# Routed expert outputs gated by ScalarE on the way out of their bank, added by VectorE in one operation

## What was changed

The scaling by the gate moves from VectorE to ScalarE, which writes the gated tile to a new buffer of two times 512 columns in SBUF. VectorE adds that buffer to x in one operation of 512 columns. The bank is given back to TensorE when ScalarE has read it (`gated`), and not when VectorE has added it. ScalarE's order becomes: SiLU of run r, gating of run r-1, and the gating of a run waits for the add of two runs earlier.

```diff
+        gated_out = sb("gated_out", [128, 2, 512])
...
@@ down_project
-                    pe.wait_ge(routed_added, r - ROUTED_FROM - 2)
+                    pe.wait_ge(gated, r - ROUTED_FROM - 2)
...
             def add_routed(r):
                 b, u = runs[r]
-                dve.wait_ge(gates_made, 1)
-                dve.wait_ge(down_made, r + 1)
+                x = g.x_tok[:, 4 * b:4 * b + 4, :].rearrange("p t d -> p (t d)")
+                dve.wait_ge(gated, r - ROUTED_FROM + 1)
                 dve.wait_ge(shared_added, b + 1)
                 dve.wait_ge(routed_added, r - ROUTED_FROM)
-                for c in range(4):
-                    t = 4 * b + c
-                    i = nc.vector.scalar_tensor_tensor(g.x_tok[:, t, :], Yb(r)[:, tile(c)], m1[:, t, u:u + 1], g.x_tok[:, t, :], ALU.mult, ALU.add)
-                i.then_inc(*routed_added.inc())
+                nc.vector.tensor_tensor(x, x, gated_out[:, r % 2, :], ALU.add).then_inc(*routed_added.inc())
...
+            def gate_output(r):
+                b, u = runs[r]
+                act.wait_ge(gates_made, 1)
+                act.wait_ge(down_made, r + 1)
+                act.wait_ge(routed_added, r - ROUTED_FROM - 1)
+                for c in range(4):
+                    i = nc.scalar.activation(gated_out[:, r % 2, tile(c)], Yb(r)[:, tile(c)], ACT.Copy, scale=m1[:, 4 * b + c, u:u + 1])
+                i.then_inc(*gated.inc())
...
             for r in range(1, len(runs)):
                 silu(r)
+                if r > ROUTED_FROM:
+                    gate_output(r - 1)
                 if ahead and r == routed_unit(NB - 1, 1):
                     nc.scalar.preload_act_table_set("natural_log_exp_and_others")
                     for b in range(ahead):
                         following.deviation(b)
                     nc.scalar.preload_act_table(ACT.Silu)
                 if in_last(r, 5):
                     following.copy(runs[r][1] - 5)
+            gate_output(len(runs) - 1)
             nc.scalar.preload_act_table_set("natural_log_exp_and_others")
```

More of the change, by code:

```diff
@@ L2122, in moe @@
         logits_made, routed, logits_exped, gates_made = s_route
-        s_run = g.signals("a_made b_made silued hidden_made down_made shared_added routed_added")
-        a_made, b_made, silued, hidden_made, down_made, shared_added, routed_added = s_run
+        s_run = g.signals("a_made b_made silued hidden_made down_made gated shared_added routed_added")
+        a_made, b_made, silued, hidden_made, down_made, gated, shared_added, routed_added = s_run
         shared = [(b, u) for b in range(NB) for u in range(EXPERTS, UNITS)]
```

## What the kernel has to compute

```python
def _L1_ffn_ref(x, gate_w, gate_bias, w1, w3, w2, sw1, sw3, sw2):   # 8 experts, top 2, 2 shared
    xt = x.reshape(-1, 128)
    scores = softmax(xt @ gate_w.T)
    _, idx = top_k(scores + gate_bias, 2)
    weights = take_along_axis(scores, idx, axis=1)
    y = zeros_like(xt)
    for e in range(8):
        gate_e = sum(where(idx == e, weights, 0.0), axis=1)
        h = silu(xt @ w1[e].T) * (xt @ w3[e].T)
        y = y + gate_e[:, None] * (h @ w2[e].T)
    z = silu(xt @ sw1.T) * (xt @ sw3.T) @ sw2.T
    return y + z
```

## Baseline

| what | before |
| --- | --- |
| median of 3 runs | 2882.42 us (2878.26 to 2884.76) |
| the profiled execution | 2882.48 us, span 2881.2 us |
| PE busy (x instructions) | 2703.5 us, 94% (x22861) |
| DVE busy | 2497.9 us, 87% (x3444) |
| ACT busy | 2060.7 us, 72% (x3902) |
| POOL busy | 912.2 us, 32% (x1042) |
| first expert stage, about | 2305 to 2428 us |
| second expert stage, about | 2775 to 2881 us |

### Its profile

One profiled execution on the slowest core, in us unless ns is written; L12 is line 12 of the kernel. 1 busy time (PEld: TensorE's weight loads), 2 busy tenths in 40 slices (PEclk: granted clock), 3 DMA queues, 4 the chain that ended last, 5 costly groups with the idle time before them and its releaser, 6 DMA issues.

```text
span 2881.2 us, 57759 instructions
## 1 busy us (share of the span) xinstructions
PE 2703.5 (94%) x22861; PEld 1230.8 (43%) x22861; DVE 2497.9 (87%) x3444; ACT 2060.7 (72%) x3902; POOL 912.2 (32%) x1042
## 2 busy tenths in 40 slices
PE   8999999999999989999999999999888799878889
PEld 2222222225666632222222356666333265466666
DVE  8999999987777699999999877776899967899756
ACT  6999999987666569999999866665767424745222
POOL 1000000014444410000000144544478545299910
PEclk9999999999999999999999999999999999989999
DMA  2000000000000010000000000000000000000000
GB/s 98 6 16 17 17 17 17 17 6 5 2 1 2 2 56 7 17 17 17 17 17 17 6 10 2 1 2 8 21 1 0 3 8 1 1 1 1 1 1 15
DMA packets 29148, 33.60 MB, mean 12 GB/s; under 512 B 13195, under 2 KB 23438, under 8 KB 28622
## 3 DMA queue, kind: packets, MB, share of 16 engines
q1 hardware_dynamic: 28878, 29.92, 3.6%
HBM read 17.58 MB, written 7.34 MB: 9 GB/s over the span
## 4 chain that ended last, share of the span: by engine, by line
PE 66%; DVE 18%; ACT 8%; issue 3%; POOL 3%; DMA 0%; SPq 0%; DVEq 0%; POOLq 0%; PEldq 0%; ACTq 0%
PE banks L402 16%; PE banks L385 11%; PE banks L378 6%; DVE max_parts L533 6%; PE banks L1136 3%; PE banks L2159 2%; PE banks L1111 2%; PE banks L2146 2%; PE banks L2148 2%; ACT probs L653 2%; PE banks L1154 2%; PE banks L1044 2%; DVE banks L2981 2%; DVE state_keys L2978 2%; DVE banks L2983 2%
## 5 line engine op out<-in xcount | busy, mean ns | idle before, releaser
L533 DVE TENSOR_REDUCE max_parts<-banks 128x2 f32<-128x1024 f32 x1024 | 1169.8, 1215 | 7.7 <-PE banks L378 6.5
L653 ACT ACTIVATE probs<-banks 128x512 f32<-128x512 f32 x2048 | 1085.5, 599 | 54.2 <-PE banks L385 27.9
L385 PE MATMUL banks<-q_parts,k_parts 51*128 51x512 bf16 x2048 | 653.6, 384 | 8.0 <-ACT probs L653 3.0
L402 PE MATMUL banks<-probs,v_heads 128*9 128x256 f32 x8032 | 633.9, 387 | 7.9 <-ACT pv_copy L664 2.0
L378 PE MATMUL banks<-k_parts,q_parts 48*128 48x512 bf16 x2048 | 594.0, 384 | 8.8 <-DVE max_parts L533 6.0
L725 POOL CAST neg_max_parts<-neg_max 128x8 bf16<-128x8 f32 x64 | 13.0, 203 | 1112.7 <-DVE neg_max L538 1112.7
L385 PEld LDWEIGHTS banks<-q_parts,k_parts 51*128 51x128 bf16 x2048 | 151.1, 94 | 483.6 <-ACT probs L653 414.6
L402 PEld LDWEIGHTS banks<-probs,v_heads 128*9 128x9 f32 x8032 | 120.8, 88 | 378.3 <-issue 340.5
L1709 POOL TENSOR_TENSOR state_times_c<-state,c_row 128x1024 f32<-128x1024 f32 x63 | 148.0, 2356 | 89.8 <-ACT c_row L2025 53.9
L1903 DVE TENSOR_TENSOR_SCAN state<-banks,state_carry,state 128x512 f32<-128x512 f32 x128 | 157.3, 1270 | 6.6 <-ACT banks L2020 4.5
L2308 ACT ACTIVATE silu_a<-banks 128x512 f32<-128x512 f32 x80 | 47.7, 597 | 156.3 <-PE banks L2146 156.2
(11 more groups left out here) (517 smaller groups left out, 4957.3 us busy)
## 6 DMA issues: line engine op xcount, KB each, us to landing
outT_half<-pv_copy SPq DMA_DIRECT2D x248, 16.0 KB
prob_sums<-pv_copy SPq DMA_DIRECT2D x248, 2.0 KB
q_scratch<-qk_parts SPq DMA_DIRECT2D x8, 384.0 KB, 3.6
k_scratch<-qk_parts SPq DMA_DIRECT2D x8, 384.0 KB, 2.5
k_parts<-k_scratch SPq DMA_DIRECT2D x28, 96.0 KB
q_parts<-q_scratch SPq DMA_DIRECT2D x28, 96.0 KB
q_parts<-neg_max_rows SPq DMA_DIRECT2D x128, 3.0 KB
ffn_weights<-moe SPq DMA_DIRECT2D x1, 1928.0 KB, 7.9
```

The lines of the kernel that those rows point to most:

```text
L385: nc.tensor.matmul(bank("exp", n, x)[:, :], K[p % 2][half_of(x, ROWS + PARTS), tile(t)], Q[p % 2][half_of(x, ROWS + PARTS), blk(j)], start ...
L402: i = nc.tensor.matmul(PVb[group:group + VD, cols], V[:, t + k, 2 * (s // NB) + x, :], PT[:, (n + k) % RING, x, cols], start=(t == 0 and c ...
L533: nc.vector.tensor_reduce(mxp[s % 2][:, :, u // NB, u % NB], Mb[m % 2].rearrange("p (x k) -> p x k", x=2), AX.X, ALU.max).then_inc(*maxed. ...
L653: nc.scalar.activation(PT[:, n % RING, x, :], bank("exp", n, x)[:, :], ACT.Exp, scale=float(HD) ** -0.5).then_inc(*exped.inc())
```

## On the chip

Change in run time: +0.57%.

The changed kernel takes 2898.44 us (median of 4 runs, 2897.66 to 2899.34), the kernel before 2882.72 us (4 runs): a ratio of 1.0057, 95% interval 1.0039 to 1.0074, or 15.7 us slower. The forecast was 2884.4 us with a range of 2881.0 to 2888.0.

A forecast was written before the change was run, and what follows sets the result against it. The prediction took TensorE to set the pace in the expert stages, with slack on VectorE and ScalarE. It added +0.5 us twice at the stage ends and +1.0 us at the table load to 2882.4: 2884.4 us, range 2881.0 to 2888.0.

The forecast's parts named there:

- The pace of an ordinary run: Expert stages, each routed unit: TensorE sets a 2.61 us period; ScalarE at 1.7 to 1.9 us and VectorE at 1.38 fit.
- The slower outcome that it weighed: Routed units: gating operations of 0.6 us each need 3.0 us of ScalarE per 2.61 us period; 2907 us; slower 0.11.
- The add of 512 columns at 0.69 us: VectorE, each routed unit: one add replaces four bank reads of 1.13 us; 0.44 us less, which buys nothing.
- Three places where a chain grows: Both stages' ends and the first stage's last block: bank to x becomes two operations in series; +2.0 us in sum.
- The wait around the table loads, +1.0 us: First stage's last block: gating goes ahead of ScalarE's layer norm table load, where the hidden product waits 2.58 us; +1.0 us.
- the chain at each stage's end, +0.5 us: End of each expert stage: eight adds of 2.36 us become about 2.15 us gating and 0.69 us add; +0.5 us, twice.

## Review

### Why the prediction was wrong

It forecast 2884.4 us, 2.0 above the kernel before, and the changed kernel took 2898.44, 15.7 above. Two things that it put at nothing are the cause of most of it, both in the first expert stage: the new add of two SBUF tensors waits for GpSimd, which cost TensorE 5.2 us, and a copy that now stands behind the gating in ScalarE's order makes TensorE wait, which cost 3.9 us. Point by point:

- **The pace of an ordinary run: right.** It held that TensorE sets a period of 2.61 us and that neither ScalarE's four gating operations (taken as 1.1 to 1.3 us, measured 1.14) nor the later SiLU would lengthen it. In the second stage the period stayed 2.61 us and TensorE waited for nobody; changed alone, that stage cost nothing that the runs can show: 2886.16 against 2885.78 us, ratio 0.9997 (0.9988 to 1.0006). The slower outcome that it weighed, gating operations of 0.6 us each, did not come about either.
- **The add of 512 columns at 0.69 us, so that no unit becomes longer: wrong, and the main cause.** The forecast took this price from a VectorE operation of that width, the product into `hidden`, which reads one operand from PSUM; the new add reads both from SBUF. Beside GpSimd's table work in the first stage it took 0.69 to 4.41 us. Each add of over 0.75 us ended 0.53 to 0.55 us behind the end of a GpSimd operation, and the longest held back the hidden product behind them until TensorE waited for it: seven runs took 23.5 us instead of 18.3, 5.2 us lost. With ScalarE's gating unchanged but its output left in PSUM all adds took 0.69 us beside the same GpSimd work, the three waits of TensorE were gone, and the kernel took 2894.92 us, ratio 1.0031 (1.0019 to 1.0042) instead of 1.0057. The row from which the forecast read TensorE's pace, 35.00 us of busy time in 35.00, also shows GpSimd busy for 32.06 of them. The Trainium skill, SBUF — State Buffer, section Who interferes with whom, states this: "A DVE instruction with two SBUF inputs contends with a GpSimd instruction that reads SBUF". The trace agrees, with 4.41 us against 0.69 us.
- **Three places where a chain grows, the two stages' ends and the table loads: a fourth was missed.** In the first stage's last block ScalarE's order became SiLU, gating of the previous run, copy of the turned layer norm. TensorE's next turn waits for that copy, so for a down projection just finished and 1.14 us of gating: two waits of 1.71 us, and 4.97 us for a run that took 3.05. With the copy alone put ahead of the gating both waits went, the stage fell from 131.6 to 127.3 us, and the kernel took 2893.64 us, ratio 1.0025 (1.0015 to 1.0035). The order was in the diff; the forecast looked at ScalarE's sum of work and not at who waits for its last piece.
- **The wait around the table loads, +1.0 us, and the chain at each stage's end, +0.5 us: near.** Measured: 2.29 against 1.35 us (+0.9), +0.6 us at the kernel's end, and +1.0 at the first stage's end, of which +0.5 is left once the copy is out of the way. The 1.0 us for the table loads stands in the forecast without a working, so that it came so near is in part luck.
- **TensorE's clock: not thought of.** The forecast added waits at their length. In the changed kernel TensorE waits 2.67 us ahead of the next layer (1.64 before), the granted clock (1.00 is 2.4 GHz, and the lower of its two levels, 1.2 GHz, is 0.50) is 0.67 on average from 2441 to 2446 us (1.00 before, from 2428 to 2433) and 0.86 from 2500 to 2525 us, and that layer's entry takes 84.1 us instead of 79.9. With the gated tile in PSUM and the copy ahead of the gating together it is 79.9 us again at 1.00; with the first alone it is 81.4 us and with the second alone 82.3, both with a lower clock at its end (0.89 and 0.79). Which of the waits lowers the clock differs from kernel to kernel: in the changed kernel it stayed at 1.00 behind the 2.29 us wait at the table loads, and with both edits it was 0.57 behind a wait of 2.26 us there. Nor did a wait of 2.65 us ahead of the next layer lower it with the gated tile in PSUM. That the longer waits are what costs the entry its clock is argued from this and not shown; these traces do not tell which wait will do it.

The sum for the profiled executions: 5.2 us by the held-up adds, 3.9 by the copies, 0.9 at the table loads, 1.0 at the stage's end and 0.3 in a slower turn are the first stage's 11.3 us; then +4.1 at the next layer's entry, -1.1 in that layer, +0.6 at the end. Another +1.9 us lies ahead of the first change, where both kernels do the same, and is the difference of two executions. With both edits together the kernel took 2890.97 us, ratio 1.0012 (1.0003 to 1.0021): by the ratios about 12 of the 15.7 us are gone, so the two causes, with the clock that came back together with them, are most of the outcome.

### What to carry to other kernels

Price a VectorE operation by a row with the same places of its operands, not the same width alone: here an add from PSUM to an SBUF tensor and an add of two SBUF tensors are both 0.69 us alone, and only the second waited for GpSimd, up to 4.41 us. When work is given to an engine with slack, ask whose wait the last instruction in its order ends; 1.14 us in front of a copy cost 1.9 us a time, though ScalarE worked only 2.3 us (SiLU, gating and copy) in those runs of 4.97 us. Look at the granted clock behind a wait of TensorE of some two microseconds: behind one of 2.26 us, eight down-projection matmuls and two up-projection matmuls took 1.7 us longer than at full clock; behind one of 2.29 us they didn't.

### What the hardware showed that was not expected

- GpSimd's operations grew too when VectorE read two SBUF operands beside them: two of 2048 columns took 8.11 us in the changed kernel and 7.28 us with the gated tile in PSUM and in the kernel before, the next one 4.85 against 4.53 us.
- VectorE's four `scalar_tensor_tensor` of the kernel before, with a PSUM and an SBUF tensor, stayed at 339 to 352 ns in all 256 instructions, those beside the same GpSimd work among them.
- Four ScalarE operations of 128 columns out of a bank take 1.14 us in a row, although one is shown as 0.37 us (median 368 ns).
